# Output product, third normalisation and the first MLP pair in one loop over tiles

**Profile.** The page is one execution under the profiler, slowest core; times in us unless marked ns, Lnnn a source line. Parts: engine busy times, 40 slices in busy tenths (PEclk is TensorE's granted clock), DMA queues, the critical chain, the costliest instruction groups (busy, mean ns, idle before and its releaser), DMA issues. The chain is left out here.

```text
span 1850.4 us, 24181 instructions
## 1 busy us (share of the span) xinstructions
PE 1711.7 (93%) x7666; PEld 1055.7 (57%) x7666; DVE 1458.4 (79%) x2715; ACT 817.3 (44%) x1415; POOL 681.4 (37%) x419
## 2 busy tenths in 40 slices
PE   8988979777899995999899999999999999999997
PEld 2333324223677774876434333335778888888885
DVE  7999999999866666754699999884976776776677
ACT  7657474444413554321577777775521111111113
POOL 5998999996264554400001030001031131231000
PEclk8999999999998997999999999999999999999999
DMA  5434344331059998764533433310000000000002
GB/s 163 124 120 121 120 129 119 105 82 53 8 198 341 414 414 289 262 231 162 160 120 110 121 99 99 99 54 36 1 35 1 35 35 1 35 35 1 1 1 91
DMA packets 117471, 213.80 MB, mean 116 GB/s; under 512 B 20163, under 2 KB 42051, under 8 KB 116569
## 3 DMA queue, kind: packets, MB, share of 16 engines
q1 hardware_dynamic: 112225, 195.47, 31.6%
q0 software_dynamic: 5120, 16.78, 2.8%
HBM read 148.94 MB, written 63.24 MB: 115 GB/s over the span
## 5 line engine op out<-in xcount | busy, mean ns | idle before, releaser
L2228 DVE TENSOR_REDUCE early_top<-att_first 128x1 f32<-128x512 f32 x480 | 303.3, 683 | 35.8 <-PE att_first L2107 35.7
L562 DVE TENSOR_TENSOR_SCAN ssm_h<-ssm_da,ssm_dbx 128x512 f32<-128x512 f32 x256 | 303.8, 1206 | 1.8 <-ACT ssm_da L441 1.5
L283 POOL TENSOR_TENSOR ssm_dbx<-ssm_u,ssm_bbc 128x2048 f32<-128x2048 f32 x63 | 285.5, 4532 | 26.0 <-DVE ssm_h L562 25.4
L2189 ACT ACTIVATE att_prob<-att_second 128x1024 f32<-128x1024 f32 x256 | 248.0, 1023 | 88.7 <-PE att_second L2128 87.1
L653 PE MATMUL ssm_y<-ssm_hc,all_ident 128*128 128x512 f32 x384 | 214.4, 641 | 42.2 <-DVE ssm_hc L528 42.2
L441 ACT ACTIVATE ssm_da<-ssm_dt,ssm_minus_a 128x512 f32<-128x512 f32 x256 | 176.7, 691 | 167.6 <-DVE ssm_h L562 167.3
L2628 ACT ACTIVATE ffn_hh<-ffn_bank 128x256 fp32r<-128x256 f32 x112 | 43.1, 385 | 407.6 <-PE ffn_bank L2585 407.6
L127 PE MATMUL ffn_bank<-pairs_wh,last_XH 128*128 128x512 f32 x448 | 175.7, 392 | 0.2 <-DVE ffn_h L2652 0.2
L128 PE MATMUL ffn_bank<-pairs_wl,last_XH 128*128 128x512 f32 x448 | 175.7, 392 | 0.0
L129 PE MATMUL ffn_bank<-pairs_wh,last_XL 128*128 128x512 f32 x448 | 174.8, 390 | 0.0
L2336 POOL TENSOR_TENSOR pairs_raw<-pairs_raw,pairs_scales 128x512 f32<-128x512 f32 x42 | 42.2, 1040 | 314.1 <-DMA pairs_raw<-in_w 314.1
(11 more groups left out here) (359 smaller groups left out, 3737.9 us busy)
## 6 DMA issues: line engine op xcount, KB each, us to landing
all_X<-in_w SPq DMA_DIRECT2D x29, 769.0 KB, 11.3
ssm_bbc<-brow_dram SPq DMA_DIRECT2D x64, 256.0 KB, 4.1
ssm_cbs<-crow_dram SPq DMA_DIRECT2D x64, 256.0 KB, 3.4
sorted_x<-ssm_zero SPq DMA_DIRECT2D x47, 256.0 KB, 3.6
sorted_y<-exp_y SPq DMA_DIRECT2D x47, 256.0 KB, 11.5
mlps_raw<-in_w SPq DMA_DIRECT2D x14, 769.0 KB, 9.3
pairs_raw<-in_w SPq DMA_DIRECT2D x6, 1536.0 KB, 6.3
v_dram<-all_sums SPq DMA_DIRECT2D x16, 512.0 KB
```

Source lines behind the costliest of these rows:

```text
L283: nc.gpsimd.tensor_tensor(dbx[:, n % 2], u[:, n // STATE % 2], bbc[:, n % RING, :].unsqueeze(1).to_broadcast([P, KC, NB]), ALU.mult).then_ ...
L562: nc.vector.tensor_tensor_scan(h[:, n % 2, c, :], da[:, i % 2, :], dbx[:, n % 2, c, :], 0.0, ALU.mult, ALU.add).then_inc(h_ready, 1)
L2189: nc.scalar.activation(prob[step % 2][:, js, :], p_second[second_place(step, pair) % 2][:], ACT.Exp, scale=DK ** -0.5).then_inc(exp_done, 1)
L2228: nc.vector.tensor_reduce(top[w % 2][:, qt, item:item + 1], p_first[first_place(m) % FIRSTS][:], AX.X, ALU.max).then_inc(max_done, 1)
```

**Starting point.**

| | us |
| --- | --- |
| median of three runs | 1855.53 |
| the three runs | 1850.66, 1855.57, 1855.53 |
| span of the profiled execution | 1850.4 |
| PE busy | 1711.7 (93%) |
| DVE busy | 1458.4 (79%) |
| ACT busy | 817.3 (44%) |
| POOL busy | 681.4 (37%) |

**Task.**

```python
x = _layernorm(x + _L1_attn_ref(x, ...), axis=-1)   # ends in out @ w_o.T
x = _layernorm(x + _L1_ffn_ref(x, ...), axis=-1)
...
def _L1_ffn_ref(x, w1, w1_scale, w3, w3_scale, w2, w2_scale):
    g = linear_dsv3(xf, w1, w1_scale)
    u = linear_dsv3(xf, w3, w3_scale)
    h = jax.nn.silu(g) * u
    y = linear_dsv3(h, w2, w2_scale)
...
def linear_dsv3(x, wq, w_scale):
    xq, xs = act_quant(x)       # per token and block of 128: xq = x / scale
    xdq = xq * xs               # and back
    return xdq @ wdq.T
```

**Change tried.** The first loop and the MLP's first pair become one loop over n with 24 rounds. In round n tile n is multiplied by w_o, tile n-5 is centred, tile n-6 turned, and MLP step n-8 does its up product. The identity product goes; ACT copies the product out of PSUM and POOL adds it to the residual in SBUF, where DVE takes the statistics and centres. The roots of four tiles are taken at once. To fit in 8 banks, the banks of the turns and of the MLP's turn and down product are single in the merged loop, and the output product has two. PE turns and multiplies down step n-9 around the up product of step n-8. POOL scales the pieces of the second pair's weights between its additions. From pair 2 on the order is as before.

```diff
+        moved_o = g.gate[:].rearrange("p e t -> p (e t)")
+        GROUP = 4
+        CENTRED, TURNED, LOWERED, AHEAD = GROUP + 1, GROUP + 2, GROUP + 3, GROUP + 4
+        po = banks[6:8]
+        pto, px = (b[:].rearrange("p (c k) -> p c k", k=P) for b in (banks[3], banks[5]))
+
+        def pt_of(n):
+            return pt[0 if n < TILES else n % 2]
+
+        def py_of(n):
+            return py[0 if n < TILES else n % 2]
...
-                if t >= RING:
-
-                    pe.wait_ge(o_x_ready, t - RING + 1)
-                pe.matmul(po[t % RING][:], g.ident[:], g.X[:, t, :], start=True, stop=False)
-                for c in range(KC):
-                    w = slice(c * DIM, (c + 1) * DIM)
-                    mm = three(pe, po[t % RING][:], th[:, t % 2, c, :], tl[:, t % 2, c, :], wo_hi[:, w], wo_lo[:, w],
...
-            turn(0)
-            for n in range(TILES + 1):
-                each(n, (-1, turn), (0, outputs), (2, turn_x))
-            up(pe, 0)
-            turn_x(TILES - 1)
-            up(pe, 1)
...
-            def root(t):
-                act.wait_ge(o_var_ready, t + 1)
-                nc.scalar.activation(o_std[:, t:t + 1], o_mv[:, t, 1:2], ACT.Sqrt, bias=o_eps[:, 0:1]).then_inc(o_std_ready, 1)
...
-                nc.vector.bn_stats(o_stats[:, t, :], po[t % RING][:]).then_inc(o_stats_ready, 1)
...
-                nc.vector.reciprocal(o_rstd[:, t:t + 1], o_std[:, t:t + 1]).then_inc(o_rstd_ready, 1)
-                dve.wait_ge(o_rstd_ready, t + 1)
-                nc.vector.tensor_scalar(g.X[:, t, :], po[t % RING][:], o_mv[:, t, 0:1], o_rstd[:, t:t + 1], ALU.subtract,
-                                        ALU.mult).then_inc(o_x_ready, 1)
...
+        MERGED = TILES + AHEAD
+
+        def on_tile(t, do):
+
+            if 0 <= t < TILES:
+                do(t)
...
+            def residual(t):
+                pool.wait_ge(o_moved, t + 1)
+                pool.tensor_tensor(g.X[:, t, :], g.X[:, t, :], moved_o, ALU.add).then_inc(residual_ready, 1)
+
+            for t in range(TILES):
+                residual(t)
+                if t == 2:
+                    pool.wait_ge(f.w_in, 16 * (f.PIECES + 1))
+                if 2 <= t < 2 + f.PIECES:
+                    f.scale_piece(pool, 1, t - 2)
             for p in range(1, FPAIRS):
-                f.scale(pool, p)
                 if p == 1:
 
                     pool.wait_ge(product, TILES)
...
+            def turn_o(t):
+                if t:
+
+                    pe.wait_ge(tl_ready, t)
+                for c in range(KC):
+                    mm = pe.transpose(pto[:, c, :], g.Y[:, t, c * P:(c + 1) * P], g.ident[:])
+                mm.then_inc(o_turned, 1)
+
+            def outputs(t):
+                pe.wait_ge(tl_ready, t + 1)
+                if t >= 2:
+
+                    pe.wait_ge(o_moved, t - 1)
+                for c in range(KC):
+                    w = slice(c * DIM, (c + 1) * DIM)
+                    mm = three(pe, po[t % 2][:], th[:, t % 2, c, :], tl[:, t % 2, c, :], wo_hi[:, w], wo_lo[:, w],
+                               c == 0, c == KC - 1)
+                mm.then_inc(product, 1)
+
+            def turn_x(t):
+                pe.wait_ge(xq_ready, t + 1)
+                if t:
+
+                    pe.wait_ge(xl_ready, t)
+                for c in range(KC):
+                    mm = pe.transpose(px[:, c, :], xq[:, t % 2, c * P:(c + 1) * P], g.ident[:])
+                mm.then_inc(x_turned, 1)
...
+                if 0 < n <= TILES:
+
+                    pe.wait_ge(hl_ready, n)
...
+                if 0 < n <= TILES:
+
+                    pe.wait_ge(y_added, n)
...
+            turn_o(0)
+            for n in range(MERGED):
+                m = n - AHEAD
+                on_tile(n + 1, turn_o)
+                on_tile(n, outputs)
+                on_tile(m - 1, turn)
+                on_tile(n - TURNED, turn_x)
+                on_tile(m, lambda t: up(pe, t))
+                on_tile(m - 1, down)
+            for n in range(TILES - 1, STEPS + 2):
                 if n + 1 < STEPS:
                     up(pe, n + 1)
-                if n <= STEPS:
+                if TILES <= n <= STEPS:
                     turn(n - 1)
-                if n >= 2:
+                if n >= TILES + 1:
                     down(n - 2)
...
+            def move_product(t):
+                act.wait_ge(product, t + 1)
+                if t:
+
+                    act.wait_ge(residual_ready, t)
+                nc.scalar.activation(moved_o, po[t % 2][:], ACT.Copy).then_inc(o_moved, 1)
+
+            def deviations(q):
+                at = slice(GROUP * q, GROUP * (q + 1))
+                act.wait_ge(o_var_ready, GROUP * (q + 1))
+                nc.scalar.activation(o_std[:, at], o_mv[:, at, 1], ACT.Sqrt, bias=o_eps[:, 0:1]).then_inc(o_std_ready, 1)
...
+            turned_hi(0)
+            for n in range(MERGED):
+                m = n - AHEAD
+                on_tile(n + 1, turned_hi)
+                on_tile(n - TURNED, quantised)
+                on_tile(n, move_product)
+                on_tile(m - 1, high)
+                on_tile(n - TURNED, x_hi)
+                if n % GROUP == 0 and 0 < n <= TILES:
+                    deviations(n // GROUP - 1)
+                on_tile(m, weigh)
...
+                dve.wait_ge(residual_ready, t + 1)
+                nc.vector.bn_stats(o_stats[:, t, :], g.X[:, t, :]).then_inc(o_stats_ready, 1)
...
+            def inverse_deviations(q):
+                at = slice(GROUP * q, GROUP * (q + 1))
+                dve.wait_ge(o_std_ready, q + 1)
+                nc.vector.reciprocal(o_rstd[:, at], o_std[:, at]).then_inc(o_rstd_ready, 1)
+
+            def centre_x(t):
+                dve.wait_ge(o_rstd_ready, t // GROUP + 1)
+                nc.vector.tensor_scalar(g.X[:, t, :], g.X[:, t, :], o_mv[:, t, 0:1], o_rstd[:, t:t + 1], ALU.subtract,
+                                        ALU.mult).then_inc(o_x_ready, 1)
...
+            turned_lo(0)
+            for n in range(MERGED):
+                m = n - AHEAD
+                on_tile(n - LOWERED, x_lo)
+                on_tile(m - 1, hidden)
+                on_tile(m - 2, add)
+                on_tile(n + 1, turned_lo)
+                on_tile(n - 1, variance)
+                on_tile(m - 1, low)
+                if n % GROUP == 1 and GROUP < n <= TILES + 1:
+                    inverse_deviations(n // GROUP - 1)
+                on_tile(n - CENTRED, centre_x)
+                on_tile(n - CENTRED, largest)
+                on_tile(n - CENTRED, block_scale)
...
```

More of the change, by code:

```diff
@@ L2328, in load, with scale_piece @@
         sp.dma_start(self.raw[:], self.a["w132"][p]).then_inc(self.w_in, 16)
+    def scale_piece(self, pool, p, k):
+        per = self.PIECE // P
+        blocks = self.raw[:, k * self.PIECE:(k + 1) * self.PIECE].rearrange("p (n k) -> p n k", k=P)
+        sc = self.scales[:, p, k * per:(k + 1) * per].unsqueeze(2).to_broadcast([P, per, P])
+        pool.tensor_tensor(blocks, blocks, sc, ALU.mult).then_inc(self.scaled, 1)
     def scale(self, pool, p):
         pool.wait_ge(self.w_in, 16 * (self.PIECES + p))
-        per = self.PIECE // P
         for k in range(self.PIECES):
-            blocks = self.raw[:, k * self.PIECE:(k + 1) * self.PIECE].rearrange("p (n k) -> p n k", k=P)
-            sc = self.scales[:, p, k * per:(k + 1) * per].unsqueeze(2).to_broadcast([P, per, P])
-            pool.tensor_tensor(blocks, blocks, sc, ALU.mult).then_inc(self.scaled, 1)
+            self.scale_piece(pool, p, k)
     def split(self, pool, p):
@@ L2393, in output_and_mlp @@
         xq = sb("o_xq", [P, 2, DIM])
-        RING = 4
-        turn_banks, po, px_banks = banks[0:2], banks[2:2 + RING], banks[2 + RING:]
-        pto, px = ([b[:].rearrange("p (c k) -> p c k", k=P) for b in pair] for pair in (turn_banks, px_banks))
+        moved_o = g.gate[:].rearrange("p e t -> p (e t)")
[7 more added lines that the diff above has]
+            return py[0 if n < TILES else n % 2]
         o_turned, th_ready, tl_ready, product = sem("o_turned"), sem("o_th_ready"), sem("o_tl_ready"), sem("o_product")
@@ L2400, in output_and_mlp @@
         o_inv_ready, xq_ready, x_turned = sem("o_inv_ready"), sem("o_xq_ready"), sem("o_x_turned")
+        o_moved, residual_ready = sem("o_moved_ready"), sem("o_residual_ready")
         xh_ready, xl_ready, factor_ready = sem("o_xh_ready"), sem("o_xl_ready"), sem("o_factor_ready")
@@ L2419, in up, with _ @@
             mm.then_inc(g_ready, 1)
[L2422 to L2426, removed]
+        MERGED = TILES + AHEAD
+        def on_tile(t, do):
+            if 0 <= t < TILES:
+                do(t)
+        @block.sync
+        def _(sp):
+            for p in range(1, FPAIRS):
+                sp.wait_ge(f.split_ready, f.PIECES * p)
+                f.load(sp, p)
+            rows = out.rearrange("(t p) d -> p t d", p=P)
+            for t in (*range(EARLY + 3), TILES - 3, TILES - 2, *range(EARLY + 3, TILES - 3), TILES - 1):
```

(174 more changed lines are left out.)

**Predicted.** PE was taken to bound the kernel before wherever the change acts. The terms -13.8 - 2 + 9.6 + 2.2 gave -4.0 us, so 1851.5 us was predicted, range 1842 to 1862.

**Outcome.** New time over old: 1.0037, so close to no change.

| | before | after |
| --- | --- | --- |
| median of 13 runs each, us | 1854.01 | 1859.84 |
| span of the profiled execution, us | 1850.4 | 1858.1 |
| PE busy in it, us | 1711.7 | 1704.0 |

The ratio of after to before is 1.0037, with a 95% interval of 1.0024 to 1.005: about 6 us slower, where 4 us faster was forecast. PE has less to do and the kernel takes longer, so PE waits more or runs slower. The lines of the kernel after that matter here: L2517 is the turn of the quantised hidden part (tile ffn_hq, written by DVE in L2701 and L2702), L2591 the silu, L2334, L2346 and L2350 are POOL's scaling and splitting of weights.

A forecast was written before the change was run, and what follows sets the result against it.

The forecast's parts named there:

- the product with the identity costs PE 0.86 us a tile: First loop's output product: removing the identity product from PE saves 0.86 us a tile, 13.8 us for 16 tiles.
- PE still sets the pace in the shared rounds: Rounds n = 9 to 15: PE needs 8.0 us a round, DVE about 7.0, so PE still bounds them.
- The slower way named in the prediction: DVE becomes the limit, losing 1.5 us in seven shared rounds, another 1 in the last eight: 1870 us; slower 0.18.
- the last eight rounds lose 1.2 us each: From n = 16: turn waits 2.8 us, the down product fills 0.23 + 1.38, so 9.6 us idle in all.
- the changes of ACT's table: Merged loop, ACT: changes of its table between root and silu cost 0.7 us.
- 2 us of idle time at the start and at the hand-over: Idle stretches where the first loop starts and where it hands over: 2 us saved.
- quantised tiles in rounds 6 to 8: Filling rounds 5 to 8: DVE has nearly all first-loop work, PE lacks the identity; costs some 1.5 us.

**Why the prediction was wrong.**

**The main cause of the slower kernel is the emptying of the merged loop: in its last eight rounds, where no output product is left, PE waits 13.4 us for the quantised hidden part.** Two things make these waits, and each was taken away alone. PE's order leaves only one up product in flight there: with the next up product issued ahead of the turn in these rounds the kernel took 1851.83 us instead of 1859.84. And POOL's work on the weights of the next pairs falls into the same rounds and stretches DVE's instructions: with that work nearly left out, the order unchanged, it took 1851.73 us. With both edits it took 1844.72 us, 9.4 us less than the 1854.09 us of the kernel before, measured beside it. So the emptying cost about 15 us by the medians, 13 by the traces.

**That the product with the identity costs PE 0.86 us a tile, 13.8 us in all: right.** With that product put back into the merged loop the shared rounds (9 to 15, in which the output product and the MLP's first steps both run) grew from 8.04 us (silus at 1350.54 and 1358.58) to 8.88, the first rounds from 3.2 to 4.03, so 16 x 0.84 = 13.4 us; the kernel took 1871.69 us, 11.9 more. The gain was there and was spent.

**That PE still sets the pace in the shared rounds, at 8.0 us: right.** They take 8.04, PE has no idle time in 47.92 us and DVE is busy for 41.27. The slower way named in the prediction, DVE as the limit of the shared rounds with 1870 us, did not come about.

**That the last eight rounds lose 1.2 us each, 9.6 in all: the step that failed.** The prediction reckoned that the turn waits 2.8 us after a step's up product (the silu, 1.91 us of DVE's chain, hand-overs), of which the down product fills 1.6. The mechanism was right and its size holds where POOL is at rest: there PE waits 1.0 us in each round, and with POOL quiet the eight steps took 48.7 us, some 11 above PE's own 37, against 9.6 + 0.7 expected with the changes of ACT's table. What was missed is what else runs in these rounds. The split of the second pair's weights must wait until the output product has read its own weights, so it begins just as the last rounds do, and the scaling of the third pair's weights follows. The eight steps took 54.4 us, some 17 above PE's own. In the first of them (9.25 us), beside the split, DVE's two quantising instructions took 1.05 and 1.30 us instead of 0.34 each; in the second (8.36 us) a small instruction ahead of the hidden part took 0.98 us instead of 0.16, and the lower clock after the long waits cost some 1.5 us; in the third (7.34 us), beside the scaling, the two took 0.82 and 1.07 us. The prediction took 1.91 us for DVE's chain from a quiet stretch and let it stand for a stretch where POOL works. The kernel before has the same stretched instructions (1.06 and 1.33 us) and PE lost nothing: the row that would have warned was there, in a stage where it cost nothing.

The Trainium skill, page "SBUF — State Buffer", section "SBUF: two separate sides", says that VectorE and GpSimd share one pair of ports as "an exclusive lock, not a bandwidth split", held for a whole instruction. The trace agrees: each of the two stretched instructions of the first long step ends 0.1 us after one of POOL's 1.24 us pieces. By the page "VectorE: DVE Perf Modes" of the Trainium skill, section "Mode 2×_2P — use both read ports for one tensor", an instruction that scales one tensor from SBUF to SBUF uses both ports and one that reads PSUM can't; the trace agrees here too, for the hidden part's own product, which reads PSUM, kept its 0.41 us beside POOL.

**That 2 us of idle time at the start and at the hand-over go: wrong.** New waits took their place. Before, PE waited 3.2 us there (0.6 for the first low part, 1.2 twice around the last tile, 0.2 for the first hidden part, beside the 1.1 us of the loop's entry); after, it is 4.3 us: 1.8 for the low parts of the first turns, which have one bank now, and 2.5 for quantised tiles in rounds 6 to 8, where the prediction had 1.5. So 1.1 us were added where 0.5 less was forecast.

From 4 us faster to 6 us slower are some 10 us. By the traces nearly 7 of them are the last eight rounds (by estimate 17 us above PE's own work instead of 10.3), 1.6 the start and the filling rounds, and 0.4 the product with the identity; the remaining 1 us is within the spread of the runs.

**What to carry to other kernels.**

When two loops are merged with a lag, price the rounds in which the lag runs out by themselves: the work that hid a chain of other engines is gone there, while the chain is as long as before, so the order of the engine that sets the pace should change for them (here: the next up product ahead of the turn). Before a chain that was hidden is laid open, look for its longest durations in the trace and not for its usual ones, and see which other engine works beside those. And see where freed buffers let background work start: here it started in the very rounds that had no slack.

**What the runs showed of the hardware that was not expected.**

A DVE instruction of 0.34 us that scales SBUF into SBUF took 1.05 to 1.33 us beside POOL's 128x512 subtractions, and 0.82 and 1.07 us beside its scaling. An instruction of only 128x4 elements with two SBUF inputs took 0.98 us instead of 0.16. Reductions (0.42 us) and instructions that read PSUM (0.41 and 0.68 us) kept their time.

The lower clock came behind waits. In the kernel after, PE waited 3.45 us and then 2.48 us with 5 us of products between, and about 1 us after the second wait the granted clock fell to 0.50 (from 1380 to 1382 us), the lower of its levels, 2.4 and 1.2 GHz; it was full again at 1383 us. Meanwhile the products of an up product started 0.43 us apart (1.28 us for three) instead of 0.23. With POOL quiet PE's waits were at most 1.8 us and the clock stayed at 1.00 from 1360 to 1420 us. So some 1.5 us of what quiet POOL gave back are the clock's, an estimate from these start times; no run held the clock up with the waits left in.
